# Making a LoRA-style conditioning path earlier in a four-layer fused kernel, with two low parts moved to accumulating DMAs and fewer buffers for the first chunks

## The chip, the cores and the metric

The kernel runs on one core of one Trainium2 chip. The metric is device time in microseconds (us) of one execution; the lower the better.

## The reference, cut to what matters

Four residual layers follow one another on x of shape (128 batches, 32 steps, 128 features), each conditioned on `cond` (128 x 128):

```python
# layer 0: gated recurrence over the 32 steps
f, i = sigmoid(x @ W_f.T + b_f), sigmoid(x @ W_i.T + b_i)
s = f + i + EPS
fn, info = f / s, i / s * (x @ W_h.T + b_h)
# scaled cumulative sums of info along the steps, plus the decayed initial hidden state (cond)
x = x + hidden
# layer 1: 2 shared experts (silu(x W1) * (x W3)) W2, plus 8 routed experts
#          gelu(x r_w1) r_w2 * gate, the 2 best of 8 by a router over [x, cond]
x = x + (shared + routed) / 4
# layer 2: modulated product
x = x + ((x * cond * scale) @ weight) * d          # d = rsqrt(einsum((cond*scale)**2, weight**2) + EPS)
# layer 3: base layer plus a rank-8 product whose factors depend on cond
ae = layernorm(cond) * ln_g + ln_b
h = gelu(ae @ w1 + b1)                             # exact gelu, by erf
x_a, x_b = split(h @ w2 + b2)                      # each (batch, 128, 8)
x = x + x @ base_layer + (x @ x_a) @ x_b.T         # per batch
```

## The kernel before, in words

Features lie on the 128 partitions and the 4096 tokens on the free axis. The tokens are cut into five tiles (`TILES`): 512, 1024, 1024, 1024 and 512 columns. Per tile layer 1 is a loop over `NK` = 12 chunks `k`: four shared ones (`k` < `NS`, two products, "z" through silu and "g" multiplied on it) and eight routed ones (one product "z", gelu, multiplied by a row of gates). `fill(t, k)` makes the products, `activate` is ScalarE's silu or gelu, `multiply` is VectorE's product, and `collect(t, k - LAG)`, three chunks later, multiplies by the down weights and sums in PSUM (`acc`, two banks). The other six banks are three pairs, `pair0` to `pair2`. The list `USES` names all users of a pair in order, each taking the next of the three (`PLACE`), and a user waits until the last user of its pair is drained. A chunk of tile 0 (512 columns) fills one bank of a pair and leaves the other empty.

Each engine has a program of its own, written out in order, and semaphores connect them. Constants such as `SCALING_AT` and `SIGMOID_AT` say in which chunk `k` the recurrence of the next tile, its routing, the late layers of the tile before and so on are placed. Tile 0 has nothing before it: its layer 0 runs alone, in one long chain over TensorE (products f, i, c), ScalarE (sigmoids, the reciprocal as Ln and Exp) and VectorE (`normalise`, `scan_initial`, `scan_scaling`, `add_initial`, `weigh`, `accumulate`, `first_residual`, lines 592 to 634). Then come the router's `logits(0)` (L908), `scores` (L426) and the ScalarE queue `reciprocal(1)` (L414, L416) with a table load before and behind it (L505, L507), before the first silu. ScalarE has one set of function tables loaded at a time; `preload_act_table_set` loads another.

In tile 0 the plain float32 product is used (`whole_product`, L886: two matmul instructions for each 512 columns); later tiles split x and the weights `w1` into a rounded high part and a low remainder, and make three products (`split_product`, L880). The high part of `w1` is ScalarE's (`round_w1`, L471, chunks 7 and 8), the low part VectorE's (`split_w1`, L644, chunks 9 and 10), each in two pieces of 1024 columns. The low parts of the down weights are already made by ScalarE writing the negative and an accumulating DMA of GpSimd adding the weights (L539, L540, L386).

The rank factors depend on `cond` alone: layer norm (`xn`, L778), a transpose (L1020), scale and bias (`aeT`, L783), the product "h" at chunk `H_AT` = 3 (L1047), gelu by its table (L520), and `generate` (L1002: 16 matmuls each) for `XA` at chunk 5 and `XB` at chunk 6, drained by ScalarE's eight activations each (`generated`, L476). `XB` is transposed at chunk 8 into `XBT` (L1058, L534). All of them are uses of pairs.

The gates of tile 0 are routed by VectorE (L664 to L697), transposed (L966), copied by ScalarE in `store_gates` at chunk `GATES_AT` = 2 (L432), sent to HBM and read back as rows broadcast to all partitions, three ahead, by SyncE (L311 to L321). The first routed chunk's `multiply(0, 4)` needs row 0.

Of the kernel before, what the change touches and what calls it, by code (L numbers as in the profile page):

```python
# [12 lines left out]
P = 128  # L13
# [38 lines left out]

LATE = 3

GATES_AT = 2
# [9 lines left out]
H_AT, XA_AT, XB_AT, XBT_AT = 3, 5, 6, 8  # L66
# [3 lines left out]
for _t in range(NT):  # L70
    for _k in range(NK):
        if _k == GATES_AT:
# [4 lines left out]
        if _t == 0 and _k == 0:  # L77
            USES.append("c1")
        if _t == 0:
            USES += {H_AT: ["h"], XA_AT: ["xa"], XB_AT: ["xb"], XBT_AT: ["xbT"]}.get(_k, [])  # L80
        else:
            USES += {MOD_AT[_t]: [f"mod{_t - 1}"], RANK_AT[_t]: [f"rank{_t - 1}"], LAST_AT[_t]: [f"last{_t - 1}"]}.get(_k, [])
# [8 lines left out]
PLACE = {name: (i % PAIRS, i // PAIRS) for i, name in enumerate(USES)}  # L91

def build(nc, xT, w0, w1, w2, w3, cond, condT, wr, vec, rbias, outT, gates_dram):
    with ExitStack() as ctx:
# [56 lines left out]
        ysq, wsq, xn = (act[:, 3, i * P:(i + 1) * P] for i in range(3))  # L152
        dT = sb("dT", [P, B])
# [58 lines left out]
        filled = [sem(f"pair_filled{i}") for i in range(PAIRS)]  # L212
        drained = [sem(f"pair_drained{i}") for i in range(PAIRS)]
        fourth_ready, cl_full, cl_spread = sem("fourth_ready"), sem("cl_full"), sem("cl_spread")
        ln_stats, ln_var, ln_log, ln_rs, ln_out = (sem(f"ln{i}") for i in range(5))
        mod_in, d_full, d_log, d_ready, w2_ready = (
# [6 lines left out]
        w1_rounded, w1_split = sem("w1_rounded"), sem("w1_split")  # L223
# [68 lines left out]
        def _(sp):  # L292
# [14 lines left out]
            for t in range(NT):  # L307
# [5 lines left out]
                for e in range(NE):  # L313
# [5 lines left out]
                    if t == 0 and 5 <= row < ROWS:  # L319
                        wait_filled(sp, ("xa", "xb")[row - 5])  # L320
# [14 lines left out]
        def _(pool):  # L335
# [48 lines left out]

            pool.wait_ge(wd_rounded, 2)
# [8 lines left out]
        def _(a):  # L394
# [6 lines left out]
            def gates(t):  # L401
# [4 lines left out]
                nc.scalar.activation(l.F, ps[:, 0:l.n], ACT.Sigmoid, bias=vec_sb[:, V_BF:V_BF + 1]).then_inc(read, 1)  # L406
                ps, read = wait_filled(a, f"i{t}")
                nc.scalar.activation(l.G[:, 0:l.n], ps[:, 0:l.n], ACT.Sigmoid,
                                     bias=vec_sb[:, V_BI:V_BI + 1]).then_inc(read, 1)
# [63 lines left out]
            def generated(name, dst, col):  # L473
                ps, read = wait_filled(a, name)
                for r in range(RANK):
                    done = nc.scalar.activation(dst.rearrange("p (b r) -> p r b", r=RANK)[:, r, :],  # L476
                                                ps[:, r * B:(r + 1) * B], ACT.Identity,
                                                bias=vec_sb[:, col + r:col + r + 1])
                done.then_inc(read, 1)
# [13 lines left out]
            add_eps(0)  # L493
# [3 lines left out]
            nc.scalar.activation(dT[:, :], dT[:, :], ACT.Exp, scale=-0.5).then_inc(d_ready, 1)  # L497
            a.preload_act_table_set("sigmoid_and_others")
            gates(1)

            scores(0)
            nc.scalar.copy(w0_hi[:, :], w0_sb[:, :]).then_inc(w0_rounded, 1)
            for t in range(NT):
# [4 lines left out]
                for k in range(NS):  # L508
                    if k == GATES_AT:
                        store_gates(t)  # L510
                    activate(t, k)
                    if k - 1 in SPLITS[t]:
                        round_hidden(t, k - 1)
                    if k == (2 if t == 0 else 1) and t + 1 < NT:
                        add_eps(t + 1)
                a.preload_act_table_set("gelu_and_others")
                for k in range(NS, NK):
                    if t == 0 and k == 4:
                        ps, read = wait_filled(a, "h")
                        nc.scalar.activation(hT[:, :], ps[:, 0:B], ACT.Gelu,  # L520
                                             bias=vec_sb[:, V_B1:V_B1 + 1]).then_inc(read, 1)
# [5 lines left out]
                    if t == 0:  # L527
                        if k == XA_AT:
                            generated("xa", XA[:, :], V_B2)
                        if k == XB_AT:  # L530
                            generated("xb", XB, V_B2 + RANK)
# [25 lines left out]
        def _(v):  # L557
# [35 lines left out]
            def normalise(t):  # L593
                l = layer0[t]
                v.wait_ge(recip_sum, t + 1)
                nc.vector.tensor_tensor(l.steps(l.fp), by_batch(l.F), by_batch(l.Sum[:, 0:l.n]),
                                        ALU.mult).then_inc(f_normed, 1)
                wait_drained(v, f"c{t}")
# [41 lines left out]

            def split_w1(i):
                v.wait_ge(w1_rounded, i + 1)
                c = w1_third(i)
                nc.vector.tensor_tensor(w1_lo[:, c], w1_raw[:, c], w1_hi[:, c].bitcast(F32),  # L644
                                        ALU.subtract).then_inc(w1_split, 1)
# [53 lines left out]
            def multiply(t, k):  # L699
                n = TILES[t][1]  # L700
                wait_drained(v, f"z{t}.{k}")
# [48 lines left out]
            def mask_rank(t):  # L750
# [3 lines left out]
                else:  # L754
# [27 lines left out]
            ps, read = wait_filled(v, "ae")  # L782
            nc.vector.tensor_scalar(aeT[:, :], ps[:, 0:B], vec_sb[:, V_LNG:V_LNG + 1], vec_sb[:, V_LNB:V_LNB + 1],  # L783
                                    ALU.mult, ALU.add).then_inc(read, 1)
# [6 lines left out]
            for t in range(NT):  # L791
# [3 lines left out]
                for k in range(NK):  # L795
# [4 lines left out]
                    multiply(t, k)  # L800
                    if k - 1 in SPLITS[t]:
# [41 lines left out]
                    if t == 0 and k in (9, 10):  # L843
                        split_w1(k - 9)
# [26 lines left out]
        def _(pe):  # L871
# [43 lines left out]
            def fill(t, k):  # L915
                n = TILES[t][1]
                up, side = (UP + k if k < NS else XUP + k - NS), SIDE + k
                ps, full = take_pair(pe, f"z{t}.{k}")
                if t == 0:
                    if k == 0:  # L920
                        pe.wait_ge(w1_in[0], 16)
# [3 lines left out]
                else:  # L925
                    if k == 0:
                        pe.wait_ge(x1_hi, t)
                        pe.wait_ge(w1_split, 1)
                    if t == 1 and k == NS:
                        pe.wait_ge(w1_split, 2)  # L930
# [5 lines left out]
                if t == 0:  # L936
                    whole_product(ps, raw_of(side), tile(X, 0), n).then_inc(full, 1)
                else:
                    split_product(ps, *w1_of(side), xs_hi[t % 2], xs_lo[t % 2], n).then_inc(full, 1)
# [40 lines left out]
            def rank_products(t):  # L980
                c0, n = TILES[t]
                ps, full = take_pair(pe, f"rank{t}")
                if t == 0:
                    wait_drained(pe, "xa")
# [13 lines left out]
            def generate(i, name):  # L998
                ps, full = take_pair(pe, name)
                for r in range(RANK):  # L1000
                    c = P + (i * RANK + r) * P
                    mm = nc.tensor.matmul(ps[:, r * B:(r + 1) * B], w3_sb[:, c:c + P], hT[:, :], start=True, stop=True)  # L1002
                mm.then_inc(full, 1)
# [11 lines left out]
            for m in range(2):  # L1015
                project(1, m)
            pe.wait_ge(ln_out, 1)
# [3 lines left out]
            pe.wait_ge(cl_spread, 2)  # L1021
# [115 lines left out]
```

## Time and profile before

| | us |
|---|---|
| median of 3 runs | 249.03 (248.89 to 250.8) |
| the profiled execution | 249.4 |
| its span, first to last instruction | 247.3 |
| TensorE busy | 235.2 (95%) |
| VectorE busy | 202.2 (82%) |
| ScalarE busy | 153.3 (62%) |
| chain that ended last: share of PE, DVE, ACT | 83%, 9%, 5% |

The span is 2.1 us shorter than the time; what lies around it is the same for every kernel of this form. PE is TensorE, DVE VectorE, ACT ScalarE, POOL GpSimd, SP SyncE. All times of rows count from the start of the span. A matmul's duration in a row includes the pipeline's tail, so the distance between starts is what it costs in a dense stretch.

### The profile page before, as it was taken

The numbers are of one execution on the slowest core, as the hardware profiler recorded it, in microseconds if no ns is written. First come the engines' busy times: TensorE is split into PE (matmuls) and PEld (weight loads), VectorE is DVE, ScalarE is ACT, GpSimd is POOL, SyncE is SP. The second block draws the span as 40 slices with busy tenths as digits, with TensorE's granted clock in tenths as the row PEclk, the third lists the DMA queues.
The fourth block names the chain that finished last, engine by engine and source line by source line (L and its number), as shares of the span: only waits on it lengthen the run. The fifth ranks groups of instructions, "written<-read, shape, count | busy, mean of one in ns | idle before, by whom it ended". The sixth has DMA issues, their size and how long they took to land.

```text
span 247.3 us, 2664 instructions
## 1 busy us (share of the span) xinstructions
PE 235.2 (95%) x879; PEld 155.6 (63%) x879; DVE 202.2 (82%) x298; ACT 153.3 (62%) x189; POOL 15.4 (6%) x40
## 2 busy tenths in 40 slices
PE   7929899999999999999999999999999999999985
PEld 2415356674666568887755768877677688656643
DVE  1697799679999696999998968997899669849373
ACT  2857558999752566986526468854845598255421
POOL 7700000003000020000000200000001000000000
PEclk9985999999999999999999999999999999999999
DMA  6950043423354366000234392001525720053121
GB/s 174 403 233 0 4 141 94 95 98 64 66 170 158 111 146 226 3 1 0 114 152 154 118 233 86 3 1 63 197 85 174 212 85 0 3 170 121 51 85 42
DMA packets 9740, 26.79 MB, mean 108 GB/s; under 512 B 1408, under 2 KB 2432, under 8 KB 9600
## 3 DMA queue, kind: packets, MB, share of 16 engines
q1 hardware_dynamic: 8832, 24.26, 28.2%
q0 software_dynamic: 608, 2.10, 4.9%
q10 hardware_dynamic: 288, 0.27, 0.3%
q8 instruction: 7, 0.11, 0.2%
q14 instruction: 5, 0.04, 0.1%
HBM read 22.31 MB, written 2.23 MB: 99 GB/s over the span
## 4 chain that ended last, share of the span: by engine, by line
PE 83%; DVE 9%; ACT 5%; issue 2%; DVEq 0%; ACTq 0%
PE pair L880 33%; PE acc L886 14%; PE acc L880 13%; PE pair L886 10%; PE pair L977 5%; PE pair L908 3%; PE pair L1002 1%; PE acc L1007 1%; DVE act L706 1%; DVE h_lo L717 1%; PE pair L1087 1%; ACT L507 1%; ACT L505 1%; ACT L487 1%; DVE g_rows L606 1%
## 5 line engine op out<-in xcount | busy, mean ns | idle before, releaser
L442 ACT ACTIVATE act<-pair 128x1024 f32<-128x1024 f32 (+1 forms) x60 | 51.8, 863 | 58.8 <-PE pair L880 55.3
L880 PE MATMUL pair<-xs_hi,w_hi 128*128 128x512 f32 x112 | 47.2, 491 | 0.7 <-DVE w_lo L644 0.5
L706 DVE TENSOR_TENSOR act<-act,g_rows 128x1024 f32<-128x1024 f32 (+1 forms) x30 | 30.3, 1008 | 17.2 <-ACT act L442 16.8
L886 PE MATMUL acc<-act,wd_sb 128*128 128x512 f32 x90 | 43.3, 592 | 0.0
L880 PE MATMUL pair<-xs_hi,w_lo 128*128 128x512 f32 x112 | 36.1, 392 | 0.0
L880 PE MATMUL pair<-xs_lo,w_hi 128*128 128x512 f32 x112 | 35.9, 391 | 0.0
L717 DVE TENSOR_TENSOR h_lo<-act,h_hi 128x1024 fp32r<-128x1024 f32 (+1 forms) x29 | 31.6, 1090 | 0.0
L880 PEld LDWEIGHTS pair<-xs_hi,w_hi 128*128 128x128 f32 x112 | 20.5, 189 | 16.1 <-issue 11.6
L455 ACT CAST h_hi<-act 128x1024 fp32r<-128x1024 f32 (+1 forms) x29 | 27.2, 938 | 0.5 <-DVE act L706 0.5
L886 PEld LDWEIGHTS acc<-act,wd_sb 128*128 128x128 f32 x90 | 17.0, 189 | 13.6 <-issue 11.5
L880 PEld LDWEIGHTS pair<-xs_hi,w_lo 128*128 128x128 f32 x112 | 21.0, 188 | 6.0 <-issue 1.7
L880 PEld LDWEIGHTS pair<-xs_lo,w_hi 128*128 128x128 f32 x112 | 21.0, 188 | 4.8
L709 DVE SCALAR_TENSOR_TENSOR act<-pair,act 128x1024 f32<-128x1024 f32 (+1 forms) x20 | 20.1, 1004 | 4.1 <-PE pair L880 2.8
L886 PE MATMUL pair<-X,post 128*128 128x512 f32 x32 | 17.6, 660 | 0.6 <-ACT act L442 0.6
L886 PE MATMUL pair<-X,w_sb 128*128 128x512 f32 x32 | 16.3, 640 | 0.4 <-DMA X<-xT 0.4
L880 PE MATMUL acc<-h_lo,wd_hi 128*128 128x512 f32 x51 | 16.5, 393 | 0.1
L880 PE MATMUL acc<-h_hi,wd_hi 128*128 128x512 f32 x51 | 16.4, 391 | 0.0
L880 PE MATMUL acc<-h_hi,wd_lo 128*128 128x512 f32 x51 | 16.3, 390 | 0.0
L706 DVE TENSOR_TENSOR act<-act,w_sb 128x1024 f32<-128x1024 f32 (+1 forms) x10 | 10.1, 1005 | 3.7 <-ACT act L442 3.7
L886 PEld LDWEIGHTS pair<-X,w_sb 128*128 128x128 f32 x32 | 6.7, 215 | 7.7 <-issue 6.5
L880 PEld LDWEIGHTS acc<-h_lo,wd_hi 128*128 128x128 f32 x51 | 9.5, 188 | 2.7 <-DVE h_lo L717 0.7
L880 PEld LDWEIGHTS acc<-h_hi,wd_hi 128*128 128x128 f32 x51 | 9.6, 188 | 2.2 <-issue 0.2
(169 smaller groups left out, 336.3 us busy)
## 6 DMA issues: line engine op xcount, KB each, us to landing
g_rows<-gates_dram SPq DMA_DIRECT2D x18, 512.0 KB, 4.7
g_rows<-gates_dram SPq DMA_DIRECT2D x12, 256.0 KB, 3.2
w_sb<-gates_dram SPq DMA_DIRECT2D x6, 512.0 KB, 3.7
X<-xT SPq DMA_DIRECT2D x3, 512.0 KB, 5.4
outT<-X SPq DMA_DIRECT2D x3, 512.0 KB, 2.6
w_sb<-w SPq DMA_DIRECT2D x1, 1088.0 KB, 9.5
post<-w SPq DMA_DIRECT2D x2, 512.0 KB, 6.1
w_sb<-gates_dram SPq DMA_DIRECT2D x4, 256.0 KB, 3.4
```

What stands on the lines that cost most here:

```text
L442: nc.scalar.activation(act[:, k % 4, 0:n], ps[:, 0:n], ACT.Silu if k < NS else ACT.Gelu).then_inc(read, 1)
L455: nc.scalar.copy(h_hi[:, i, 0:n], act[:, k % 4, 0:n]).then_inc(hid_hi, 1)
L487: a.preload_act_table_set("natural_log_exp_and_others")
L505: a.preload_act_table_set("natural_log_exp_and_others")
L507: a.preload_act_table_set("silu_and_others")
L706: nc.vector.tensor_tensor(h, h, gate_rows[(t * NE + e) % ROWS][:, 0:n], ALU.mult).then_inc(gated, 1)
L709: nc.vector.scalar_tensor_tensor(out=h, in0=ps[:, 0:n], scalar=0.5, in1=h, op0=ALU.mult, op1=ALU.mult).then_inc(read, 1)
L717: nc.vector.tensor_tensor(h_lo[:, i, 0:n], act[:, k % 4, 0:n], h_hi[:, i, 0:n].bitcast(F32), ALU.subtract).then_inc(hid_lo, 1)
L880: mm = nc.tensor.matmul(ps[:, c], w, x[:, c], start=first and w is w_hi and x is x_hi, stop=last and x is x_lo)
L886: mm = nc.tensor.matmul(ps[:, c], w, x[:, c], start=first, stop=last)
L908: mm = nc.tensor.matmul(ps[:, i * NE:(i + 1) * NE], X[:, (t0 + i) * P:(t0 + i + 1) * P], wr_sb[:, 0:NE], start=False, stop=(i == r.nt - 1))
L977: mm = nc.tensor.matmul(ps[:, c], w[:, g * P:(g + 1) * P], x[:, c], start=first, stop=last)
```

## The change

- The path to the rank factors starts early. `xn` is made right behind `normalise(0)`, ScalarE does scale and bias behind its sigmoid table load, "h" shares the pair of "ae" (its other bank), gelu is worked out as (1 + erf(z / sqrt 2)) * z by an Erf activation and one VectorE instruction, and the factor 0.5 goes into `generated` as its scale. `generate` now writes `acc`, which tile 0 doesn't need yet: the XB half while tile 0's recurrence ends, drained by ScalarE between `gates(1)` and `scores(0)`, the XA half behind chunk 1, drained between `activate(0, 1)` and `add_eps(1)`. Small matmuls of zeros (`keep_warm`) stand in between: 5, 1 and 1.
- `w1`'s low parts: ScalarE writes the negative next to the rounded copy, and GpSimd adds `w1` by an accumulating DMA, in two pieces; `split_w1` goes.
- The shared chunks of tile 0 use one pair for z and g, a bank each, with semaphores `up_filled` and `up_drained` between; each has its own quarter of `act`.
- `store_gates(0)` moves from chunk 2 to 3, the product c of tile 1 from behind chunk 0 to behind chunk 1, `candidate(1)` and half of `normalise(1)` likewise. `add_eps(1)` moves from behind silu 2 to behind silu 1 (and the XA drain).
- SyncE loads x of tile 1 and `w3` ahead of `w1`.

```diff
+WARM_AE, WARM_H, WARM_XA = 5, 1, 1
-GATES_AT = 2
+GATES_AT = (3, 2, 2, 2, 2)
-H_AT, XA_AT, XB_AT, XBT_AT = 3, 5, 6, 8
+XBT_AT = 8
+C1_AT = 1
...
-        USES.append(f"z{_t}.{_k}")
+        if _t > 0 or _k >= NS:
+            USES.append(f"z{_t}.{_k}")
...
# SyncE
+            sp.dma_start(tile(X, 1), tile(xT, 1)).then_inc(x_in[1], 16)
+            sp.dma_start(w3_sb[:, :], w3).then_inc(w3_in, 16)
             sp.dma_start(w1_raw[:, w1_third(0)], w1[:, w1_third(0)]).then_inc(w1_in[0], 16)
-            sp.dma_start(tile(X, 1), tile(xT, 1)).then_inc(x_in[1], 16)
...
-            sp.dma_start(w3_sb[:, :], w3).then_inc(w3_in, 16)
# GpSimd
+            for i in range(2):
+                pool.wait_ge(w1_rounded, 2 * (i + 1))
+                pool.dma_start(w1_lo[:, w1_third(i)], w1_raw[:, w1_third(i)], accum_op=ALU.add).then_inc(w1_split[i], 16)
             pool.wait_ge(wd_rounded, 2)
# ScalarE
+                if t == 0 and k < NS:
+                    a.wait_ge(up_filled, k + 1)
+                    ps = pair[PLACE[f"g0.{k}"][0]][:, UP_BANK]
+                    nc.scalar.activation(act[:, k, 0:n], ps, ACT.Silu).then_inc(up_drained, 1)
+                    return
...
                 nc.scalar.copy(w1_hi[:, w1_third(i)], w1_raw[:, w1_third(i)]).then_inc(w1_rounded, 1)
+                nc.scalar.mul(w1_lo[:, w1_third(i)], w1_raw[:, w1_third(i)], -1.0).then_inc(w1_rounded, 1)
+            def scale_cond():
+                ps, _ = wait_filled(a, "ae")
+                nc.scalar.activation(aeT[:, :], ps[:, 0:B], ACT.Identity, bias=vec_sb[:, V_LNB:V_LNB + 1],
+                                     scale=vec_sb[:, V_LNG:V_LNG + 1]).then_inc(ae_scaled, 1)
+            def hidden_erf():
+                a.wait_ge(h_full, 1)
+                ps = pair[PLACE["ae"][0]][:, BANK:BANK + B]
+                nc.scalar.activation(h_z, ps, ACT.Identity, bias=vec_sb[:, V_B1:V_B1 + 1]).then_inc(h_biased, 1)
+                a.wait_ge(h_biased, 1)
+                nc.scalar.activation(h_e, h_z, ACT.Erf, scale=0.5 ** 0.5).then_inc(h_erf, 1)
...
-            add_eps(0)
             a.wait_ge(ln_log, 1)
             nc.scalar.activation(rs[:, 1:2], rs[:, 0:1], ACT.Exp, scale=-0.5).then_inc(ln_rs, 1)
             a.wait_ge(d_log, 1)
             nc.scalar.activation(dT[:, :], dT[:, :], ACT.Exp, scale=-0.5).then_inc(d_ready, 1)
+            add_eps(0)
             a.preload_act_table_set("sigmoid_and_others")
+            scale_cond()
+            hidden_erf()
             gates(1)
+            a.wait_ge(factors_made, 1)
+            generated(acc, XB, V_B2 + RANK).then_inc(factors_read, 1)
             scores(0)
...
-                    if k == GATES_AT:
+                    if k == GATES_AT[t]:
                         store_gates(t)
                     activate(t, k)
+                    if t == 0 and k == 1:
+                        a.wait_ge(factors_made, 2)
+                        generated(acc, XA[:, :], V_B2).then_inc(factors_read, 1)
...
-                    if k == (2 if t == 0 else 1) and t + 1 < NT:
+                    if k == (1 if t == 0 else 1) and t + 1 < NT:
                         add_eps(t + 1)
                 a.preload_act_table_set("gelu_and_others")
                 for k in range(NS, NK):
-                    if t == 0 and k == 4:
-                        ps, read = wait_filled(a, "h")
-                        nc.scalar.activation(hT[:, :], ps[:, 0:B], ACT.Gelu,
-                                             bias=vec_sb[:, V_B1:V_B1 + 1]).then_inc(read, 1)
# VectorE
             normalise(0)
+            v.wait_ge(ln_rs, 1)
+            nc.vector.tensor_scalar(xn[:, :], cond_sb[:, :], mv[:, 0:1], rs[:, 1:2], ALU.subtract,
+                                    ALU.mult).then_inc(ln_out, 1)
             scan_initial(0)
             v.wait_ge(scan_consts, 16)
             scan_scaling(0)
             add_initial(0)
+            v.wait_ge(h_erf, 1)
+            nc.vector.scalar_tensor_tensor(out=hT[:, :], in0=h_e, scalar=1.0, in1=h_z, op0=ALU.add,
+                                           op1=ALU.mult).then_inc(wait_filled(v, "ae")[1], 1)
             weigh(0)
-            v.wait_ge(ln_rs, 1)
-            nc.vector.tensor_scalar(xn[:, :], cond_sb[:, :], mv[:, 0:1], rs[:, 1:2], ALU.subtract,
-                                    ALU.mult).then_inc(ln_out, 1)
             accumulate(0)
             first_residual(0)
...
                     multiply(t, k)
+                    if t == 0 and k == 0:
+                        normalise_forget(1)
...
                     if t == 0:
-                        if k == 0:
+                        if k == 1:
                             candidate(1)
-                        if k == 1:
-                            normalise(1)
+                            normalise_input(1)
...
-                    if t == 0 and k in (9, 10):
-                        split_w1(k - 9)
# TensorE
+                if t == 0 and k < NS:
+                    ps, full = take_pair(pe, f"g0.{k}")
...
+                    whole_product(ps[:, UP_BANK], raw_of(up), tile(X, 0), n).then_inc(up_filled, 1)
+                    whole_product(ps[:, SIDE_BANK], raw_of(side), tile(X, 0), n).then_inc(full, 1)
+                    return
...
+            def keep_warm(count):
+                for i in range(count):
+                    nc.tensor.matmul(acc[:, NE:BANK], blank[:, 0:P], blank[:, NE:BANK], start=True, stop=True)
...
             for m in range(2):
                 project(1, m)
+            pe.wait_ge(cl_spread, 2)
+            keep_warm(WARM_AE)
             pe.wait_ge(ln_out, 1)
             pe.wait_ge(ident_ready, 1)
             ps, full = take_pair(pe, "ae")
             nc.tensor.transpose(ps[:, 0:P], xn[:, :], ident[:, :]).then_inc(full, 1)
-            pe.wait_ge(cl_spread, 2)
+            keep_warm(WARM_H)
+            pe.wait_ge(ae_scaled, 1)
+            pe.wait_ge(w3_in, 16)
+            nc.tensor.matmul(ps[:, BANK:BANK + B], w3_sb[:, 0:P], aeT[:, :], start=True, stop=True).then_inc(h_full, 1)
+            keep_warm(WARM_XA)
+            wait_drained(pe, "ae")
+            pe.wait_ge(d_ready, 1)
+            generate(1)
             logits(0)
...
                     fill(t, k)
+                    if t == 0 and k == C1_AT:
+                        project(1, 2)
+                        pe.wait_ge(factors_read, 1)
+                        generate(0)
...
+                        if k == LAG and t == 0:
+                            pe.wait_ge(factors_read, 2)
```

## Rows read from the trace of the kernel before

**Rows 1.** Stretches of the span: length, busy time of each engine, granted clock
```profile
core 0: us, PE busy (x) PEld busy (x) DVE busy (x) ACT busy (x) POOL busy (x), PEclk, DMA share, GB/s
16.90:23.60 6.70, 5.43 (x13) 3.37 (x14) 5.37 (x19) 3.46 (x5) 0.00 (x0) 0.50 0.00 0
...
28.00:50.00 22.00, 22.00 (x99) 13.60 (x99) 19.69 (x20) 17.13 (x34) 0.00 (x0) 1.00 0.37 103
50.00:68.00 18.00, 17.20 (x62) 10.82 (x60) 16.32 (x35) 16.13 (x17) 2.10 (x2) 1.00 0.28 68
68.00:120.00 52.00, 51.96 (x209) 37.29 (x208) 46.45 (x59) 33.42 (x34) 1.26 (x2) 1.00 0.31 98
```

**Rows 2.** Timeline of PE: start, busy, instruction [idle before it and its releaser]
```profile
16.31 0.33 PE L1020 MATMUL pair<-ident,act 128*128 128x128 f32 x1 [3.50 <-DVE act L778]
...
18.16 1.87 PE L908 MATMUL pair<-wr_sb,X 128*128 128x8 f32 x8 [1.38 <-DVE X L633]
19.89 3.76 PE L886 MATMUL pair<-X,post 128*128 128x512 f32 x4
...
28.13 3.64 PE L886 MATMUL pair<-X,post 128*128 128x512 f32 x8
...
36.13 1.95 PE L1002 MATMUL pair<-hT,w_sb 128*128 128x128 f32 x16
...
47.61 1.90 PE L908 MATMUL pair<-wr_sb,X 128*128 128x8 f32 x16
```

**Rows 3.** Timeline of ACT
```profile
13.97 1.12 ACT L406 ACTIVATE Fb<-pair,vec_sb 128x1024 f32<-128x1024 f32 x1
...
20.08 0.20 ACT L426 ACTIVATE route<-pair 128x32 f32<-128x32 f32 x1 [3.98 <-PE pair L908]
20.69 1.28 ACT L505 ACT_TABLE_LOAD   x1
25.44 0.60 ACT L442 ACTIVATE act<-pair 128x512 f32<-128x512 f32 x1
28.33 0.26 ACT L432 COPY gates_T<-pair 32x128 f32<-32x128 f32 x1 [0.48 <-PE pair L966]
38.11 2.31 ACT L476 ACTIVATE XA<-pair,vec_sb 128x128 f32<-128x128 f32 x8 [2.05 <-PE pair L1002]
44.19 1.15 ACT L471 CAST w_hi<-post 128x1024 fp32r<-128x1024 f32 x1
47.78 1.05 ACT L467 CAST xs_hi<-X 128x1024 fp32r<-128x1024 f32 x1
63.46 1.03 ACT L442 ACTIVATE act<-pair 128x1024 f32<-128x1024 f32 x1
```

**Rows 4.** Timeline of DVE
```profile
12.40 1.26 DVE L606 TENSOR_TENSOR_SCAN g_rows<-g_rows 128x528 f32<-128x528 f32 x1 [0.19 <-ACT g_rows L421]
15.31 0.69 DVE L622 TENSOR_TENSOR g_rows<-g_rows 128x512 f32<-128x512 f32 x1
15.91 0.34 DVE L778 TENSOR_SCALAR act<-cond_sb,mv,rs 128x128 f32<-128x128 f32 x1
17.42 0.69 DVE L633 TENSOR_TENSOR X<-X,g_rows 128x512 f32<-128x512 f32 x1
...
34.99 0.67 DVE L706 TENSOR_TENSOR act<-act,g_rows 128x512 f32<-128x512 f32 x1
45.05 1.22 DVE L633 TENSOR_TENSOR X<-X,Fb 128x1024 f32<-128x1024 f32 x1
...
56.35 1.23 DVE L644 TENSOR_TENSOR w_lo<-post,w_hi 128x1024 fp32r<-128x1024 f32 x1
65.32 1.22 DVE L709 SCALAR_TENSOR_TENSOR act<-pair,act 128x1024 f32<-128x1024 f32 x1
```

**Rows 5.** Timeline of SP, and the first gate row's issue and us to landing
```profile
30.74 8.12 SPq L321 DMA_DIRECT2D g_rows<-gates_dram  x5
...
g_rows<-gates_dram SPq DMA_DIRECT2D x1, 256.0 KB, 3.4
```

More of the change, by code:

```diff
@@ L152, in build @@
         ysq, wsq, xn = (act[:, 3, i * P:(i + 1) * P] for i in range(3))
+        h_z, h_e = (act[:, 2, i * B:(i + 1) * B] for i in range(2))
         dT = sb("dT", [P, B])
@@ L215, in build @@
         ln_stats, ln_var, ln_log, ln_rs, ln_out = (sem(f"ln{i}") for i in range(5))
+        ae_scaled, h_full, h_biased, h_erf = (sem(n) for n in ("ae_scaled", "h_full", "h_biased", "h_erf"))
+        factors_made, factors_read = sem("factors_made"), sem("factors_read")
         mod_in, d_full, d_log, d_ready, w2_ready = (
@@ L318, in _ @@
                         sp.wait_ge(gated, t * NE)
-                    if t == 0 and 5 <= row < ROWS:
-                        wait_filled(sp, ("xa", "xb")[row - 5])
+                    if t == 0 and row == 5:
+                        sp.wait_ge(factors_made, 2)
                     sp.dma_start(gate_rows[row % ROWS][:, 0:n], at[e * n:(e + 1) * n].partition_broadcast(P)).then_inc(
@@ L399, in _, with gates @@
             a.wait_ge(const_step, 2)
-            def gates(t):
+            def gates(t, between=None):
                 l = layer0[t]
@@ L406, in gates @@
                 nc.scalar.activation(l.F, ps[:, 0:l.n], ACT.Sigmoid, bias=vec_sb[:, V_BF:V_BF + 1]).then_inc(read, 1)
+                if between is not None:
+                    between()
                 ps, read = wait_filled(a, f"i{t}")
@@ L527, in _ @@
                     if t == 0:
[L528 to L531, printed above, removed]
                         if k == XBT_AT:
@@ L700, in multiply @@
                 n = TILES[t][1]
+                if t == 0 and k < NS:
+                    v.wait_ge(up_drained, k + 1)
+                    ps, read = wait_filled(v, f"g0.{k}")
+                    nc.vector.scalar_tensor_tensor(out=act[:, k, 0:n], in0=ps[:, SIDE_BANK], scalar=0.5,
+                                                   in1=act[:, k, 0:n], op0=ALU.mult, op1=ALU.mult).then_inc(read, 1)
+                    return
                 wait_drained(v, f"z{t}.{k}")
@@ L935, in fill @@
                 ps, full = take_pair(pe, f"g{t}.{k}")
[L936 to L939, printed above, removed]
+                split_product(ps, *w1_of(side), xs_hi[t % 2], xs_lo[t % 2], n).then_inc(full, 1)
             def collect(t, k, half=None):
@@ L996, in last_products, with generate @@
                 grouped(ps, XBT, um, c0, n, first=False).then_inc(full, 1)
-            def generate(i, name):
-                ps, full = take_pair(pe, name)
+            def generate(i):
                 for r in range(RANK):
                     c = P + (i * RANK + r) * P
-                    mm = nc.tensor.matmul(ps[:, r * B:(r + 1) * B], w3_sb[:, c:c + P], hT[:, :], start=True, stop=True)
-                mm.then_inc(full, 1)
+                    mm = nc.tensor.matmul(acc[:, r * B:(r + 1) * B], w3_sb[:, c:c + P], hT[:, :], start=True, stop=True)
+                mm.then_inc(factors_made, 1)
+            def keep_warm(count):
+                for i in range(count):
+                    nc.tensor.matmul(acc[:, NE:BANK], blank[:, 0:P], blank[:, NE:BANK], start=True, stop=True)
             pe.wait_ge(blank_ready, 1)
@@ L1042, in _ @@
                     if t == 0:
-                        if k == H_AT:
-                            wait_drained(pe, "ae")
-                            pe.wait_ge(w3_in, 16)
-                            ps, full = take_pair(pe, "h")
-                            nc.tensor.matmul(ps[:, 0:B], w3_sb[:, 0:P], aeT[:, :], start=True,
-                                             stop=True).then_inc(full, 1)
-                        if k == XA_AT:
-                            wait_drained(pe, "h")
-                            generate(0, "xa")
-                        if k == XB_AT:
-                            generate(1, "xb")
                         if k == XBT_AT:
-                            wait_drained(pe, "xb")
+                            pe.wait_ge(factors_read, 1)
                             ps, full = take_pair(pe, "xbT")
```

49 lines of the change are left out of this document (23 added, 26 removed).

## The prediction

> **What bounds the kernel now.** I read the busy shares first (TensorE 95%, VectorE 82%, ScalarE 62%), then the stretches [rows 1]: from 68 us to the tail PE is busy 51.96 of every 52 us, so nothing that the change does to a buffer or a queue pays there; only what brings the start of that dense part forward does. Then the chain of waits in order of time: up to 18.1 us it runs through ScalarE and VectorE (tile 0's recurrence, its last step being L633 [rows 4]), from there over PE's eight logits matmuls, ScalarE's scores and its queue of table load, Ln, Exp, table load to the first silu at 25.44 [rows 3], and from 26 us on through PE, with VectorE nearly full as well (19.69 of 22 us [rows 1]). Then the timelines of the engines. Two things stand out. PE is idle for 3.5 us before the transpose at 16.31, and from 16.9 to 23.6 us its granted clock is 0.50, the 1.2 GHz level [rows 1, 2]: 8 logits matmuls take 1.87 us where 16 take 1.90 later, and four products take 3.76 where eight take 3.64. And ScalarE is idle for 3.98 us before the scores [rows 3].
>
> Unit prices, all at the 2.4 GHz level: a float32 matmul of 512 columns costs 0.43 us (8 in 3.64 less a tail of about 0.16), the 16 of `generate` 1.78, 8 logits matmuls 0.87 [rows 2]; the eight activations of `generated` keep ScalarE for 2.04 (2.31 less their last one's overlap), a 1024-column ScalarE pass 1.05 to 1.15, a table load 1.28 [rows 3].
>
> **Step 1, the early factor path (10 to 18 us).** `xn` (0.34, costing 0.25 between its neighbours) lands in the 0.19 us for which VectorE waits before the first scan [rows 4]: free. The two small Exps move ahead of `add_eps(0)`, where ScalarE waits too, so that the sigmoid table load begins when the first scan does: 12.40 + 1.28 = 13.7. The transpose must wait for five `keep_warm` matmuls (each half a float32 matmul's price, 0.21, as bfloat16 makes one pass; I estimate 1.05 together), behind f and i of tile 1, which end at about 12.3: ready at 13.6, in time. Then scale and bias 0.3, two matmuls and semaphore 0.35, bias 0.35, erf 0.35: 15.1. Estimates; a 128-column activation costs 0.25 to 0.29 in `generated` [rows 3]. VectorE reaches the new `hT` step at 15.31, where `weigh` starts now [rows 4]. So no wait, with 0.2 us to spare; `weigh` starts at 15.6, `accumulate` (which waits for it, with no `xn` between) at 16.3 instead of 16.16, and L633 ends at 18.24 instead of 18.11: +0.13.
>
> ScalarE starts `gates(1)` at 15.15 instead of 13.97 and needs 2.2 for both: 17.4. `generate(1)` runs 15.7 to 17.5. XB is drained 17.6 to 19.65, when the scores can start; logits end at 18.3 + 0.87 = 19.2. So the scores move from 20.08 to 19.65, and with the same queue behind them the first silu moves from 25.44 to 25.0: -0.43. The gain from the clock (1.0 us on the logits) is mostly eaten by the XB drain on ScalarE. **Here the clock matters.** I take it that it stays at 2.4 GHz: PE's quiet time shrinks from 5.4 us with 0.5 us of work (12.8 to 18.16) to gaps of at most 1 us between five small pieces. The trace shows no such mixture, so it's a judgement.
>
> The Trainium skill ("TensorE: Matmul & The Clock Gate", Part 4: PE-mode transpose) says that transposes don't count as activity for the clock; the row agrees as far as it goes, since the transpose at 16.31 did not stop the fall at 16.9. It speaks against counting on the transpose; the zeros and `generate` are plain matmuls. If they weren't enough, rival B would be the result.
>
> **Step 2, tile 0's shared chunks.** PE: g0.0 19.2 to 20.9, g0.1 to 22.6, c of tile 1 to 24.35, `generate(0)` to 26.1; it is no longer held by the silu, because the pairs are shared. ScalarE: silu 0 at 25.0, silu 1 at 25.5, then it waits for `generate(0)` and drains XA 26.2 to 28.3, `add_eps(1)` to 29.35, silu 2 to 29.85, and only then `store_gates(0)`: 29.85 instead of 28.33, +1.5 [rows 3]. SyncE's reads of the gate rows follow it: the first is issued at 30.74 and lands 3.4 later, at 34.15 [rows 5]; after the change 35.65. VectorE now asks for it at 34.99 [rows 4], so today there is 0.85 of slack.
>
> VectorE after: multiply 0 at 25.6 (0.6 each), forget half of normalise to 27.35, multiply 1 to 27.95, candidate to 29.2, input half to 30.35, multiply 2 (silu 2 is just done) to 30.9, `w0_lo` 31.4, multiply 3 to 32.0, scan_initial (2.25) to 34.2. **There it stands until 35.65 for gate row 0**: a new wait of 1.45 us. Behind it in its queue stand the scaling scan, add, weigh, accumulate and L633 of tile 1, with multiplies 5 to 7: today from 34.99 to 45.05, of which 0.67 is a wait for ScalarE's gelu of chunk 7 that goes (that gelu moves from behind two drains to about 38). So L633 of tile 1 starts at 35.65 + 10.06 - 0.77 (that wait and 0.1 at chunk 6) = 44.9 instead of 45.05, and x1 of tile 1 is ready at 46.1. Without the row's wait it would be at 44.6.
>
> PE in that time: its work behind 26 us loses 1.72 (chunk 1's products, now made earlier) + 3.56 (both generates) + 0.22 (h) = 5.5 us, so it comes to logits(1) at about 43 and waits there for x1: logits(1) from 46.1 instead of about 47.5. PE is no longer the bound of this stage; VectorE is.
>
> **Step 3, tile 0's end.** ScalarE has 2 x 1.05 = 2.1 us more (the negatives) and is done at 44.4, before x1: hidden by VectorE's wait. It rounds x1 at 46.1 instead of 47.78 [rows 3], -1.7, and everything behind on ScalarE is its own queue (gelu 9, table, scores, f and i of tile 2, table, gelu 10, the down weights, gelu 11, table, Ln, Exp, table): the first silu of tile 1 at 61.75 instead of 63.46. VectorE loses `split_w1`, 2 x 1.15 = 2.3 us [rows 4], so multiply(1, 0), at 65.32 now and 0.8 behind its silu, follows that silu directly: 62.8. That is -2.5, and PE's second chunk of tile 1 hangs on it (its pair must be drained) and starts its dense run 2.5 to 2.6 earlier. The accumulating DMAs (512 KB each; the like of them with 768 KB exists now) start at 40.5 and 44.5, and even 7 us later they are there before chunk 0 of tile 1 at 55 and chunk 4.
>
> **The sum.** Earlier silu 0: -0.43. Row 0's wait takes it back and leaves x1 at -0.15. ScalarE no longer last at x1: -1.7 in all. `split_w1` gone from VectorE: -0.8. Together -2.5 to -2.6. From 68 us on the same dense work. Profiled execution 249.4 - 2.55 = 246.85; against the median, 249.03 (0.4 below it), 246.5. I give **246.6**.
>
> **Unknown costs, from both sides.** h path: 15.1, from 14.7 (activations at 0.25) to 16.1 (each a third dearer, and a semaphore more): below 15.3 nothing is won, beyond it each us goes into x1 and XB, so 0 to +0.8. Erf: there is no row. The nearest is a silu or gelu of the same size, 0.3; if it needed a table of its own, two loads of 1.28 [rows 3] would come in, +2.3 on ScalarE's chain and the result near 249. Accumulating DMAs: nothing waits, so 0, at worst some tenths on gate rows beside them.
>
> **Rivals.**
> A. *The rows come in time, or the queue has slack that I don't see*: x1 at 44.6, gain 1.5 more, 245.1. For: VectorE's own busy time allows it, ScalarE is free at 44.4. Against: store_gates stands visibly behind XA and `add_eps` in one in-order queue.
> B. *The clock falls all the same* (slower than before). From 16.9 at half rate: `generate(1)` ends at 18.1, XB +0.5, logits to 20.0, g0.0 and g0.1 3.4 each instead of 1.7 until it rises, `generate(0)` ends at about 29.4 instead of 26.1, and XA, store_gates, row 0 follow by 3.3 to 3.6: 246.8 + 3.6 = 250.4. It decides when the XA drain is over 2.5 us late. For: a clock of 0.50 is in this very stretch now. Against: that fall followed a nearly idle PE.
> C. *Small delays eat half of it*: hT late by 1 us moves x1 of tile 0, XB and the rest, 247.7 to 248.5. For: seven hand-overs between engines in 3 us, 0.2 slack. Against: the rows leave room.
> D. *The dense part doesn't follow*: something else (a DMA of w1's low part) is late at 55 us: no change, 249. Against: 8 us of slack.
>
> **Chances.** Forecast 0.5, A 0.17, B 0.12, C 0.16, D with the erf table 0.05. Range 244.8 to 249.6; B's 250.4 lies outside it. About 1% (2.5 us) is what a measurement can tell from no change. My forecast lies on that edge: with A and a little over half of it, faster by over 1% 0.5; within 1% 0.38 (the rest, C, D); slower by over 1%, 0.12 cut a little for a B that costs less: 0.1, which leaves 0.4 for within.
>
> **What would show it.** Right: granted clock 1.00 from 9 to 28 us; the first silu near 25.0; store_gates near 29.9 and a wait of VectorE of 1 to 1.5 us for a gate row at 34 to 36; PE waiting for L633's x1 at 43 to 46; no L644; the first silu of tile 1 near 61.8. Wrong: a stretch at 0.50 (B), a wait of VectorE for erf near 15.4 (C), a table load around the Erf, no wait at the gate row (A), or PE idle before chunk 0 of tile 1.

## The result, and the profile after

| | before | after |
|---|---|---|
| median | 249.11 us (19 runs) | 248.15 us (19 runs) |
| fastest and slowest | 248.45 to 251.93 | 245.87 to 249.34 |
| profiled execution, span | 249.4, 247.3 | 249.12, 247.0 |

The ratio is 0.9945, with a 95% interval of 0.9923 to 0.9966: faster by 0.55%, 1.4 us (1.0 us by the two medians). I had forecast 246.6, a gain of 2.5 us; 248.15 lies in the range of 244.8 to 249.6. So the sign is right and the gain is about half of what I gave. The interval lies within 1% of no change, the outcome to which I had given 0.4, against 0.5 for faster by over 1%.

Follow the timeline of the kernel after, first in the prologue (start, busy, instruction, [idle before it and its releaser]).

```profile
11.38 1.23 PE L1047 MATMUL acc<-Cb 128*128 128x504 bf16 x5
12.45 0.27 PE L1066 MATMUL pair<-ident,act 128*128 128x128 f32 x1
...
15.41 2.05 PE L1042 MATMUL acc<-hT,w_sb 128*128 128x128 f32 x16 [1.24 <-DVE hT L820]
...
18.00 1.06 PE L947 MATMUL pair<-wr_sb,X 128*128 128x8 f32 x8 [0.39 <-DVE X L673]
...
24.15 1.95 PE L1042 MATMUL acc<-hT,w_sb 128*128 128x128 f32 x16
```

```profile
12.96 0.46 ACT L498 ACTIVATE aeT<-pair,vec_sb 128x128 f32<-128x128 f32 x1
14.00 0.37 ACT L504 ACTIVATE act<-pair,vec_sb 128x128 f32<-128x128 f32 x1 [0.58 <-PE pair L1070]
14.40 0.31 ACT L506 ACTIVATE act<-act 128x128 f32<-128x128 f32 x1
14.62 1.10 ACT L421 ACTIVATE Fb<-pair,vec_sb 128x1024 f32<-128x1024 f32 x1
...
19.54 0.29 ACT L443 ACTIVATE route<-pair 128x32 f32<-128x32 f32 x1
...
24.93 1.08 ACT L456 ACTIVATE act<-pair 128x512 f32<-128x512 f32 x2
26.13 2.31 ACT L510 ACTIVATE XA<-acc,vec_sb 128x128 f32<-128x128 f32 x8
28.16 1.18 ACT L438 ACTIVATE fp<-fp,eps_c 128x1024 f32<-128x1024 f32 x1
29.19 0.64 ACT L456 ACTIVATE act<-pair 128x512 f32<-128x512 f32 x1
29.66 0.24 ACT L449 COPY gates_T<-pair 32x128 f32<-32x128 f32 x1
```

The logits take 1.06 us where they took 1.87 [rows 2]; the first silu starts at 24.93 (I gave 25.0; 25.44 before [rows 3]); `store_gates` at 29.66 (29.85). Erf (L506) takes 0.31 us and no table load stands around it. Then VectorE and, behind it, tile 0's end:

```profile
15.08 0.28 DVE L820 SCALAR_TENSOR_TENSOR hT<-act 128x128 f32<-128x128 f32 x1
...
32.02 2.34 DVE L646 TENSOR_TENSOR_SCAN Sb<-fp,seeds 128x1056 f32<-128x1056 f32 x1
34.57 0.69 DVE L746 TENSOR_TENSOR act<-act,g_rows 128x512 f32<-128x512 f32 x1 [0.20 <-DMA g_rows<-gates_dram]
...
43.68 1.22 DVE L673 TENSOR_TENSOR X<-X,Fb 128x1024 f32<-128x1024 f32 x1
...
54.25 1.23 DVE L616 SCALAR_TENSOR_TENSOR Sb<-Fb,Gb 128x1024 f32<-128x1024 f32 x1 [4.31 <-ACT Gb L425]
...
65.09 1.23 DVE L749 SCALAR_TENSOR_TENSOR act<-pair,act 128x1024 f32<-128x1024 f32 x1
```

The new wait for gate row 0 is there, but of 0.20 us, not 1.45. L673, which completes x1 of tile 1, starts at 43.68, 1.4 us earlier than before (45.05 [rows 4]) and 1.2 earlier than I gave. Yet the first shared product of tile 1 is multiplied at 65.09, only 0.2 earlier than before. Between 45 and 54 us 1.1 us of lead are lost. The timelines of PE and ScalarE and the stretches of the span (columns as in [rows 1]) say where:

```profile
43.09 0.33 PE L943 MATMUL pair<-cl_sb,quarter 128*128 128x64 f32 x2
44.95 3.18 PE L947 MATMUL pair<-wr_sb,X 128*128 128x8 f32 x16 [1.54 <-DVE X L673]
```

```profile
50.99 1.11 ACT L421 ACTIVATE Fb<-pair,vec_sb 128x1024 f32<-128x1024 f32 x1 [2.60 <-PE pair L919]
```

```profile
28.00:43.00 15.00, 14.17 (x40) 6.73 (x40) 14.77 (x13) 10.91 (x17) 0.88 (x1) 1.00 0.31 99
43.00:45.00 2.00, 0.46 (x4) 0.24 (x2) 2.00 (x4) 1.55 (x3) 0.22 (x1) 1.00 1.09 227
45.00:52.00 7.00, 7.00 (x26) 6.13 (x27) 4.71 (x10) 3.99 (x5) 0.64 (x1) 0.53 0.99 248
52.00:57.00 5.00, 5.00 (x17) 3.13 (x16) 2.54 (x8) 4.07 (x5) 0.00 (x0) 0.98 0.01 4
```

PE, which was dense here before, now waits 1.54 us for x1, and then makes 16 matmuls of 8 columns. The granted clock falls to 1.2 GHz at 45.4 us and rises again at 52.2 (0.53 over the 7 us from 45 to 52). The logits take 3.18 us instead of 1.90 [rows 2], the products f and i of tile 2 twice their time, and ScalarE waits 2.6 and 0.9 us for them. The change had removed one fall of the clock (16.9 to 23.6 us [rows 1]) and made another. This is one profile, of an execution of 249.12; experiment 1 shows a shorter fall at the same place.

### The profile page after: what moved, and what is told of

Read it like the earlier page. It is cut to its first block, busy times and chain, and to the rows that moved or that the text cites. A ratio compares the mean times of both kernels' runs of the same rounds, so it can differ in the third digit from the quotient of the medians.

```text
span 247.0 us, 2680 instructions
## 1 busy us (share of the span) xinstructions
PE 236.1 (96%) x886; PEld 157.5 (64%) x886; DVE 200.8 (81%) x296; ACT 155.4 (63%) x193; POOL 16.5 (7%) x42
## 4 chain that ended last, share of the span: by engine, by line
PE 79%; DVE 9%; ACT 7%; issue 3%; DMA 2%; DVEq 0%; ACTq 0%
PE pair L919 34%; PE acc L919 13%; PE acc L925 11%; PE pair L925 8%; PE pair L1018 5%; PE pair L947 3%; PE acc L1051 1%; DMA g_rows<-gates_dram 1%; ACT act L464 1%; DVE Gb L650 1%; ACT XA L510 1%; DVE Fb L667 1%; DVE X L673 1%; PE acc L1042 1%; DVE act L746 1%
## 5 line engine op out<-in xcount | busy, mean ns | idle before, releaser
L464 ACT ACTIVATE act<-pair 128x1024 f32<-128x1024 f32 (+1 forms) x56 | 48.8, 873 | 58.0 <-PE pair L919 54.7
L749 DVE SCALAR_TENSOR_TENSOR act<-pair,act 128x1024 f32<-128x1024 f32 (+1 forms) x16 | 17.3, 1082 | 2.9 <-PE pair L919 2.9
L925 PE MATMUL pair<-X,post 128*128 128x512 f32 x32 | 15.8, 601 | 1.0 <-DVE Cb L623 0.8
L925 PE MATMUL pair<-X,w_sb 128*128 128x512 f32 x32 | 15.1, 598 | 0.2 <-DMA X<-xT 0.2
L395 POOL DMA_DIRECT2D X<-Fb x3 | 2.5, 840 | 126.7 <-DVE Fb L667 126.7
```

The costliest lines, as they stand in the source:

```text
L395: pool.dma_start(tile(X, t), layer0[t].F, accum_op=ALU.add).then_inc(h_added, 16)
L464: nc.scalar.activation(act[:, k % 4, 0:n], ps[:, 0:n], ACT.Silu if k < NS else ACT.Gelu).then_inc(read, 1)
L749: nc.vector.scalar_tensor_tensor(out=h, in0=ps[:, 0:n], scalar=0.5, in1=h, op0=ALU.mult, op1=ALU.mult).then_inc(read, 1)
L925: mm = nc.tensor.matmul(ps[:, c], w, x[:, c], start=first, stop=last)
```

## The experiments

Theory T: what was lost is the clock, at PE's wait for x1 of tile 1. Rival R: the queues of ScalarE and VectorE set the time, whatever the clock. Twelve runs follow, in three groups, each group on one chip with the kernel before beside it. Each execution also gives its mean clock, so the times can be sorted by it. The changed kernel, 31 executions (19 above and 12 of the control):

| mean clock | executions | median us |
|---|---|---|
| 1.0 | 4 | 246.2 |
| 0.993 | 17 | 248.0 |
| 0.986 | 9 | 249.2 |
| 0.979 | 1 | 251.8 |

The mean says how much clock was lost, not where: each row can hold falls at different places.

**1. The control, and the wait filled.** The second kernel has, in `logits(t)` ahead of the wait:

```diff
+                if t == 1:
+                    for i in range(4):
+                        nc.tensor.matmul(ps[:, BANK:BANK + 2 * P], ident[:, :], w0_sb[:, 0:2 * P], start=True, stop=True)
                 wait_x1(pe, t)
```

> The changed kernel once more, beside the next three on the same chip, so that they can be compared with it and not only with the kernel before. Theory T (what is lost is lost to the clock: PE waits 1.5 us for x1 of tile 1 at about 43.4, then makes 16 tiny logits matmuls, and the granted clock falls to 0.5 at 45): most executions have a mean clock of 0.993 or 0.986 and lie near 248 and 249.2. Rival R (the time is set by the queues of ScalarE and VectorE, whatever the clock): no relation of the time to the mean clock beyond 0.3 us.

> The changed kernel with four float32 matmuls of 256 columns (0.43 us each, results unused, into the free bank of the logits' pair) ahead of PE's wait for x1 of tile 1. T: the clock stays at 1.00 from 28 to 68 us; ScalarE's waits for f and i of tile 2 (2.6 and 0.9 us in the changed kernel's profile) shrink to under 0.5 together; time 246.0 to 246.5, that is 1.2 to 1.8 us below the control's median. R: the clock stays up but ScalarE's or VectorE's own work takes its place, time within 0.4 us of the control.

Measured: the control 249.0 (ratio to before 0.996, 0.9929 to 0.999), with the four matmuls 247.07 (0.9909, 0.988 to 0.9938): 1.9 us less by the medians for a kernel that only does more work, though the two intervals still overlap a little. 6 of 12 executions have a clock of 1.0 (2 of 12 in the control), and their median is 246.06. With parts 4 and 5 there are three pairs of kernels with and without this filling (in part 4 with one matmul more, ahead of tile 0's wait): 18 of 30 executions at full clock with it, 3 of 36 without. All six profiles with it show a clock of 1.00 from 43 to 57 us; all five of the changed kernel and its variants without it show a fall there. In the control's profile (247.66) it is shorter, from 47.6 to 51.0 us, and begins behind the logits, which still take 1.95 us:

```profile
45.39 1.95 PE L947 MATMUL pair<-wr_sb,X 128*128 128x8 f32 x16 [1.54 <-DVE X L673]
47.22 0.85 PE L919 MATMUL pair<-x_hi,w_hi 128*128 128x512 f32 x2
47.87 1.05 PE L919 MATMUL pair<-x_hi,w_lo 128*128 128x512 f32 x2
```

T holds. But two executions took 250.7 and 250.9. The profiled one is one of them, and its clock had fallen in the prologue:

```profile
14.41 0.38 PE L1050 MATMUL acc<-Cb 128*128 128x504 bf16 x1
15.70 3.17 PE L1045 MATMUL acc<-hT,w_sb 128*128 128x128 f32 x16 [0.91 <-DVE hT L820]
18.66 0.47 PE L943 MATMUL pair<-cl_sb,quarter 128*128 128x32 f32 x2
18.94 1.85 PE L950 MATMUL pair<-wr_sb,X 128*128 128x8 f32 x8
20.65 6.65 PE L925 MATMUL pair<-X,post 128*128 128x512 f32 x8
```

This is my rival B, as a matter of some executions: with the gaps that `keep_warm` leaves, the clock holds in some executions and falls in others. The 8 products of chunks 0 and 1 take 6.65 us here instead of 3.68.

**2. The prologue without its small matmuls** (`WARM_AE, WARM_H, WARM_XA = 0, 0, 0`).

> The changed kernel without its three groups of small matmuls (7 in all) in the prologue. T (the prologue's clock is held by them): a stretch at 0.50 somewhere between 15 and 26 us, the scores and the first silu late by 0.5 to 1 us, XA's drain late by 2 to 3.6 us, and 1.5 to 3.5 us more than the control. Rival: generate's 16 plain matmuls hold the clock alone, no change beyond 0.4 us (the transpose would even come 1 us earlier, for nothing).

Measured: 251.42 (ratio 1.0079, 1.0039 to 1.0119), 2.4 us above the control; none of 8 executions at 1.0. In its profile the clock is down from about 15 to 18.4 us:

```profile
14.00:17.00 3.00, 1.75 (x8) 1.75 (x9) 2.96 (x5) 2.52 (x4) 0.00 (x0) 0.66 0.58 231
17.00:18.00 1.00, 1.00 (x7) 1.00 (x7) 0.97 (x3) 0.00 (x0) 0.00 (x0) 0.50 0.00 0
```

```profile
18.81 2.30 ACT L510 ACTIVATE X<-acc,vec_sb 128x128 f32<-128x128 f32 x8 [2.25 <-PE acc L1042]
20.84 0.30 ACT L443 ACTIVATE route<-pair 128x32 f32<-128x32 f32 x1
```

`generate(1)` is late, so the drain of XB starts at 18.81 and the scores at 20.84, later than in the kernel before (20.08 [rows 3]). Against the changed kernel the scores are 1.3 us late (I expected 0.5 to 1) and XA's drain 1.1 (I expected 2 to 3.6). Seven matmuls of zeros decide whether this change is a gain or a loss.

**3. The kernel before with its idle PE filled** (14 and 6 matmuls of zeros in tile 0's recurrence).

> The kernel before, with 14 and 6 matmuls of zeros in PE's idle time of tile 0's recurrence, nothing else. T: the clock stays at 1.00 from 13 to 28 us; the logits take 0.9 instead of 1.87, the first silu comes 1.0 us earlier (24.4), and the rest of tile 0, where PE is dense from 26 us, starts 1.0 earlier as far as VectorE lets it: 0.7 to 1.2 us below the kernel before. Rival: VectorE and ScalarE take it up behind the silu, under 0.4 us.

Measured: 249.27, equal to the kernel before (0.9986, 0.9959 to 1.0013), against my expectation. The silu does come earlier, at 24.54, and the 6 executions at full clock have a median of 248.3. But PE is now done with chunk 0 earlier and waits longer:

```profile
20.79 1.88 PE L886 MATMUL pair<-X,w_sb 128*128 128x512 f32 x4
25.19 1.98 PE L886 MATMUL pair<-X,post 128*128 128x512 f32 x4 [2.52 <-ACT act L442]
```

Five of the other executions lie at 0.993 and 249.7. The profile of `before_all` (part 5), which has the same filling and two waits of GpSimd besides, shows a fall behind this gap. So the clock alone, in the old order, is worth nothing by the median, and about 0.9 us in the executions that keep it; one gap is exchanged for another.

**4. All gaps filled, and one part undone at a time.** `all_warm` has 5, 3 and 6 small matmuls, one of 256 columns in float32 ahead of the wait for x1 of tile 0 and the four of experiment 1.

> The changed kernel with every gap of PE up to tile 1's logits filled: 5, 3 and 6 small matmuls of zeros instead of 5, 1 and 1, one float32 matmul of 256 columns ahead of the wait for x1 of tile 0 and four ahead of that of tile 1. T (the lost gain is clock, in two places whose outcome changes from execution to execution): nearly all executions with a mean clock of 1.0, median 246.1, at most 1 us between the fastest and the slowest; 3.0 us below the kernel before. R (another limit of the same size stands behind): no lower than the 247.1 of the run with only the four.

> The changed kernel with 5, 3 and 6 small matmuls in the prologue, nothing ahead of the logits. T: the prologue's fall (which one in a few executions has) goes, the one at 45 us stays: hardly any execution at 1.0, most at 0.993 or 0.986, median 248.0 to 248.6. Rival (the prologue is where the clock is lost): as good as the run with all gaps filled.

> All gaps filled, but w1's low parts made by VectorE as before the change (two passes of 1.15 us behind chunks 9 and 10), no negatives and no accumulating DMAs. My step 3 says that VectorE is then late at the first product of tile 1: 0.8 us more than all_warm. Rival: the two passes fit into VectorE's wait for the second sigmoid of tile 2 (4.3 us in the changed kernel's profile, about 1 with the clock held) and cost at most 0.3, or ScalarE without the negatives is earlier and it is even faster.

> All gaps filled, and the gates of tile 0 stored behind silu 1 and the drain of XA, ahead of silu 2, instead of behind silu 2 (chunk 2, as before the change). My step 2 says that VectorE waits for gate row 0: the row comes 0.4 us earlier, the wait of 0.2 us goes, time 0.1 to 0.3 less than all_warm. Rival: the transpose at chunk 2 makes PE wait for its pair and c of tile 1's place moves up, so silu 2 is later and it is slower by up to 0.5.

Measured: 247.45 (ratio 0.9918, 0.9888 to 0.9948) for all gaps; 248.33 (0.9958, 0.9931 to 0.9986) for the prologue alone, with one execution of 12 at 1.0; 247.31 (0.994, 0.9911 to 0.9969) and 247.47 (0.9926, 0.9897 to 0.9954) for the two ablations, which are not apart from `all_warm` here. I had expected 246.1 and hardly any spread; 8 of 12 executions were at 1.0, but they ran from 245.95 to 247.89, and by the median it is what rival R said. The profile of `all_warm` (246.01) is the clean picture of the change:

```profile
44.99 1.95 PE L950 MATMUL pair<-wr_sb,X 128*128 128x8 f32 x16
...
61.95 0.73 PE L919 MATMUL pair<-xs_hi,w_hi 128*128 128x512 f32 x2 [0.63 <-ACT act L464]
```

```profile
45.00:52.00 7.00, 7.00 (x36) 5.45 (x36) 5.56 (x11) 6.26 (x7) 0.50 (x1) 1.00 1.00 250
```

and VectorE multiplies the first product of tile 1 at 61.93, against 65.32 before [rows 4]: 3.4 us, which is the difference of the two executions (249.4 - 246.01).

The four of 12 executions below full clock, all at 0.993, were not profiled. A place that the filling does not reach is the end of the kernel: in the profile of `best` (part 5; 247.69, mean clock 0.993) the clock is at 1.00 up to 238.6 us, then at 1.2 GHz until 242.1, behind PE's waits of 1.07 and 0.34 us for VectorE.

The executions near 247.9 at full clock have another cause. VectorE's first steps in a profile of 246.01 (`all_warm`) and in one of 247.97 (`all_warm_gate2`):

```profile
6.33 0.23 DVE L602 TENSOR_SCALAR ysT<-condT_sb 128x128 f32<-128x128 f32 x1 [2.78 <-DMA w_sb<-w]
```

```profile
6.59 2.28 DVE L602 TENSOR_SCALAR ysT<-condT_sb 128x128 f32<-128x128 f32 x1 [3.04 <-DMA w_sb<-w]
```

and GpSimd in the latter:

```profile
6.38 0.21 POOL L365 COPY g_rows<-condT_sb 128x16 f32<-128x16 f32 x1
...
6.62 0.98 POOL L377 MEMSET seeds<- 128x1056 f32 x1
7.54 0.98 POOL L378 MEMSET fp<- 128x1056 f32 x1
...
8.73 0.24 POOL L365 COPY seeds<-condT_sb 128x32 f32<-128x32 f32 x1
```

The step is released by a DMA that lands at 5.5 to 6.6 us. Started between 6.20 and 6.36 it ran in 0.23 in every profile; started at 6.59 here, and at 6.42 in that of `all_warm_w1dve`, it ended at 8.87 and 8.86, when GpSimd's row of memsets had ended. (Started at 5.5 to 5.9, in four profiles, it ended at 6.4, behind the memset before this row, which ends at 6.3.) The whole recurrence is then 1.8 us late. The Trainium skill ("SBUF — State Buffer", Who interferes with whom) describes the port pair that VectorE and GpSimd share as a lock held for a whole instruction, the loser fully blocked, and lets a VectorE step with one input, such as this one, take it only in a 2-port mode. The rows agree with the blocking, 2.28 us for an instruction of 0.23; they differ in that it lasted over several memsets, not one, and no run shows the mode of this step.

**5. Both disturbances out.** `best` is `all_warm` with

```diff
+            pool.wait_ge(mod_in, 3)
             nc.gpsimd.memset(seeds[:, :], 0.0).then_inc(scan_consts, 1)
...
+            pool.wait_ge(x1_ready, 1)
             nc.gpsimd.memset(own[:, :, :], 1.0).then_inc(own_ready, 1)
```

> All gaps of PE filled as in all_warm, and GpSimd kept off VectorE's way: it waits for VectorE's first products before its two long memsets (seeds, fp), and makes `own` behind tile 0's recurrence. Theory S (executions at full clock lie at 246.0 or at 247.9 because VectorE's L602 step, started after 6.4 us, is held until GpSimd's memsets end at 8.7): no execution at full clock above 247.0, median 245.5 to 246.2. Rival: the held step is the sign of a late DMA that would be late anyway; the upper group stays.

> The kernel before with its idle PE filled (14 and 6 matmuls) and the same two waits of GpSimd. With both disturbances out of both kernels this against best is the worth of the change's structure: by my steps 2 and 3, with the row's wait as small as it was (0.2 to 0.4), 2.3 to 2.8 us. So 248.0 to 248.6 if best has 245.8. Rival (the change's gain is mostly its clock): under 1.2 us between the two.

> As best, but without the four matmuls ahead of PE's wait for x1 of tile 1. T: the clock falls at 45 us in most executions: mean clock 0.993 or 0.986, 1.3 to 3 us above best. Rival (the steadier prologue alone holds it): within 0.5 us of best.

> As best, but w1's low parts by VectorE. The step that failed to separate in the noise before: my step 3 gives 0.8 us more than best, the profile of all_warm_w1dve (PE waits 0.5 us for L680, then second product of tile 1 on time) gives 0.5 to 0.7. Rival: 0.3 or less.

| kernel | median us | ratio to before (interval) | at full clock |
|---|---|---|---|
| before | 249.7 | | none of 23 |
| best | 246.51 | 0.9872 (0.9826 to 0.9919) | 4 of 6, 246.3 |
| before_all | 249.34 | 0.9973 (0.9945 to 1.0001) | 3 of 12, 248.35 |
| best_nofill | 248.14 | 0.9937 (0.9907 to 0.9966) | none of 12 |
| best_w1dve | 247.04 | 0.988 (0.9835 to 0.9926) | 6 of 6, 247.04 |

`best` beats both kernels, by 1.3% against the kernel before, though its median misses the 245.5 to 246.2 that I expected. None of its four executions at full clock was above 246.66, and none of the six of `best_w1dve` above 247.60, where the same kernel with its memsets in the old place had four of 11 at 248.4 to 248.6. Over all three kernels of part 4 the late group is 11 of 29; here it is none of ten. Theory S is supported, but not proven: in every profile of this part the step started before 6.4, so none shows a late start without the memsets. Taking the four matmuls out costs 1.6 us and no execution is left at full clock: T again. Undoing the accumulating DMAs costs 0.5 us by the medians, 0.76 among executions at full clock (247.04 against 246.28, six and four executions; in part 4, 0.5 between the medians of the early groups, 247.09 and 246.55); PE then waits for VectorE's low part:

```profile
55.71 0.70 PE L925 MATMUL pair<-xs_hi,w_hi 128*128 128x512 f32 x2 [0.53 <-DVE w_lo L682]
```

The structure of the change, both kernels at full clock, is worth 248.35 - 246.28 = 2.1 us (three and four executions), a little less than the 2.3 to 2.8 expected. And the kernel before is at full clock in only 3 of 12 executions even so (6 of 12 in experiment 3): in the profile of `before_all` the clock falls behind PE's wait for the silu.

```profile
20.00:24.00 4.00, 2.21 (x6) 0.66 (x4) 3.29 (x19) 3.94 (x4) 0.00 (x0) 1.00 0.00 0
24.00:27.00 3.00, 2.27 (x3) 0.92 (x4) 1.88 (x2) 1.18 (x3) 0.00 (x0) 0.69 0.00 0
```

Not tried: the kernel before with only the accumulating DMAs, or with only the shared pairs; how much the pairs give by themselves stays open.

## Why the prediction was right, and where it was not

- **Step 1 (early factor path): right.** hT starts at 15.08 behind `add_initial`, without a wait; the scores at 19.54 (19.65), the first silu at 24.93 (25.0). The clock there held in the profiles of the changed kernel and its control, as I judged, but only by the seven matmuls (experiment 2), and not in every execution (experiment 1, where at least the 6 of 12 at a mean of 1.0 kept it).
- **Step 2, the wait for gate row 0: right in kind, mis-sized.** 0.20 us for 1.45. The row came at 34.47 instead of 35.65: `store_gates` was 0.2 earlier than I had it, SyncE's write of the gates took 1.4 us to completion (29.93 to 31.34) where it had taken 2.1 (28.61 to 30.74), and the read landed after 3.13 instead of 3.4. So x1 of tile 1 was 1.2 us earlier than forecast. Storing the gates earlier (`all_warm_gate2`) brought nothing that these runs can show: in its profile VectorE has no wait for the row, but waits 0.35 for PE at multiply 3 instead.
- **Step 2, PE's wait for x1: seen, and its price missed.** This is the step that failed. I wrote that PE comes to logits(1) at about 43 and waits there, and took the wait as free because VectorE bounds the stage. I had weighed the clock only for the prologue (rival B). Here the clock falls behind the wait, and the products behind it are on the path. It is the wait that matters: with it filled, the same 16 tiny matmuls run at full clock. How much they add to an unfilled wait was not tested. By the medians filling it is worth 1.9 us (experiment 1), 0.9 (experiment 4, `all_warm` against `pro_warm`) and 1.6 (experiment 5).
- **Step 3: right where the clock holds.** VectorE's part of the low halves is worth 0.8 by my sum and 0.76 at full clock. The accumulating DMAs made nobody wait. The dense part followed one for one.
- **The sum.** With the clock held: profile of `all_warm` 246.0, median of the changed kernel's four executions at full clock 246.2, my 246.6. With the clock as it is: 248.15. The forecast described one execution in eight. That the time still lies in the range is in part luck: two errors of opposite sign stood in the sum. With the clock held, the first product of tile 1 is multiplied at 61.93 instead of the 62.8 that I gave, mostly because the gate row's wait was 1.2 us shorter; in the profile of 249.12 the fall of the clock then takes 3.2 us (65.09).
- **Rivals.** B happened in kind (a clock fall taking back the gain) but at another place and mostly without turning the sign. A (the row in time) is close to what the rows show. C and D did not occur.

## What to carry to other kernels

Where a change lifts work off a dense TensorE, look at what it will then wait for, and at what stands behind the wait: behind a wait of 1.54 us the clock was halved from 45.4 to 52.2 us in one profile and from 47.6 to 51.0 in another, and a few useless matmuls in the wait brought back 0.9 to 1.9 us. Look at the end of the kernel too, where such a fall remained. When a kernel's executions spread more than its parts explain, sort them by their mean clock before comparing medians. A memory-fill on GpSimd that costs nothing by itself seems able to hold a VectorE step for as long as it lasts (2.28 us here); let it wait until the chain is past.

## What the runs showed of the hardware that I had not expected

- The granted clock differs from execution to execution of the same program: 1.0, 0.993, 0.986 and 0.979 as means over the span, each level 1.2 to 2.6 us apart in the changed kernel's time (the last is a single execution). The kernel before was never at 1.0 in the 89 executions beside these runs.
- The clock can fall while PE has work: in the profile of 249.12 PE waited for 1.54 us up to 44.95, was then busy without a gap from 45 to 52 us (7.00 of 7.00), and the fall came at 45.4; in the control's it came at 47.6, 2.2 us behind the end of the same wait.
- A VectorE step of 0.23 us lasted 2.28 and 2.44 us beside GpSimd's memsets, depending on under 0.1 us in a DMA's landing (started at 6.33 or at 6.42).
- The same 16 KB write of the gates took 1.4 us to completion in one profile and 2.1 in the other.
